# Layer-1 experts: the accumulators are read back and added a quarter at a time inside the following stage

## What was changed

The sums are no longer formed at the end of a layer-1 FFN stage. Its SyncE still issues the 16 reads, but nobody in that stage waits for them: their semaphores and the targets of the third and fourth accumulator (two new SBUF tiles, where the table of rows and the transposed activations served before) outlive the stage. The following stage adds a quarter, takes its statistics and computes its scales (`add_quarter`, `quarter_scales_dve`). In attention, quarter 0 comes ahead of the first chunk, quarter 1 ahead of chunk 2, quarters 2 and 3 after chunks 0 and 2, and VectorE's loop over chunks is unrolled. In the layer-2 FFN, VectorE forms all four quarters one after the other, and ScalarE, no longer VectorE, normalises the tiles; the store of x into the accumulator waits for the fourth quarter. The other call of the layer-2 FFN keeps the old path.

```diff
@@ -45,6 +45,7 @@
         self.ctx = ctx
         self.made = []
         self.pools = []
+        self.older = []
 
     def sig(self, name, ahead=0):
         s = Signal(self.ctx.enter_context(self.nc.semaphore(self.prefix + name)), ahead)
@@ -67,10 +68,17 @@
     def ps(self, name, shape, dt=F32):
         return self.ctx.enter_context(self.nc.psum_tensor(self.prefix + name, shape, dt))
 
+    def clears(self, older):
+
+        self.older = older
+
     def ready(self):
 
         nums = [s.sem.num for s in self.made]
         self.nc.sync.sem_clear(range(min(nums), max(nums) + 1))
+        if self.older:
+            nums = [s.sem.num for s in self.older]
+            self.nc.sync.sem_clear(range(min(nums), max(nums) + 1))
         if self.pools:
             nums = [s.sem.num for s in self.pools]
             self.nc.sync.sem_clear(range(min(nums), max(nums) + 1))
@@ -103,6 +111,8 @@
             return ctx.enter_context(nc.sbuf_tensor(name, shape, dt))
 
         self.pool_dmas = [Signal(ctx.enter_context(nc.semaphore(f"pool_dma{n}")), 0) for n in range(10)]
+        self.acc_even = [Signal(ctx.enter_context(nc.semaphore(f"acc_even{q}")), 0) for q in range(4)]
+        self.acc_odd = [Signal(ctx.enter_context(nc.semaphore(f"acc_odd{q}")), 0) for q in range(4)]
         self.fields = sb("fields", [P, TILES, D + 8])
         self.x = self.fields[:, :, 0:D]
         self.sums = self.fields[:, :, D:D + 6]
@@ -1039,7 +1049,58 @@
             out_product(B - 1)
 
 
-def l1_ffn(core):
+class L1Sums:
+
+
+    def __init__(self, core, s):
+        self.third = s.sb("third", [P, TILES, D])
+        self.fourth = s.sb("fourth", [P, TILES, D])
+        self.acc = [core.x, core.all_xn, self.third, self.fourth]
+        self.even, self.odd = core.acc_even, core.acc_odd
+
+
+def add_quarter(dve, core, sums, q):
+
+    c8 = slice(q * 8, (q + 1) * 8)
+    acc = sums.acc
+    dve.wait_ge(sums.even[q].sem, 32)
+    dve.tensor_tensor(core.x[:, c8, :], core.x[:, c8, :], acc[1][:, c8, :], ALU.add)
+    dve.wait_ge(sums.odd[q].sem, 32)
+    dve.tensor_tensor(acc[2][:, c8, :], acc[2][:, c8, :], acc[3][:, c8, :], ALU.add)
+    dve.drain()
+    dve.tensor_tensor(core.x[:, c8, :], core.x[:, c8, :], acc[2][:, c8, :], ALU.add)
+    dve.drain()
+    for c in (2 * q, 2 * q + 1):
+        new_sums_dve(dve, core, c)
+    dve.drain()
+
+
+def quarter_scales_dve(dve, core, s, q, ln_eps=1e-5):
+
+    c8 = slice(q * 8, (q + 1) * 8)
+    me, mo = core.sums[:, c8, 1], core.sums[:, c8, 4]
+    t0, t1, t2 = (core.ln_t[:, i, c8] for i in range(3))
+    dve.tensor_tensor(t0, me, mo, ALU.add)
+    dve.tensor_tensor(t1, me, mo, ALU.subtract)
+    dve.tensor_tensor(t2, core.sums[:, c8, 2], core.sums[:, c8, 5], ALU.add)
+    dve.drain()
+    dve.tensor_scalar(core.mean[:, c8], t0, 0.5, None, ALU.mult)
+    dve.tensor_tensor(t1, t1, t1, ALU.mult)
+    dve.tensor_scalar(t2, t2, 1.0 / D, ln_eps, ALU.mult, ALU.add)
+    dve.drain()
+    dve.scalar_tensor_tensor(t2, t1, 0.25, t2, ALU.mult, ALU.add).then_inc(s.var_ready.sem, 1)
+    dve.drain()
+
+
+def quarter_scales_pool(pool, core, s):
+
+    for q in range(4):
+        pool.wait_ge(s.var_ready.sem, s.var_ready.past(q))
+        for c in (2 * q, 2 * q + 1):
+            ln_scale_pool(pool, core, s, c)
+
+
+def l1_ffn(core, carried):
     nc, w = core.nc, core.w
     EXPERTS, _, F = w["L1_ffn_w_gate"].shape
     CAP = 64
@@ -1111,7 +1172,7 @@
         gs = s.sb("gs", [F, 2, P])
         hp = s.sb("hp", [F, 2, 2 * P])
         yo = s.sb("yo", [P, RING, D])
-        acc = [core.x, core.all_xn, table_rows[:, :, 0:D], xnt[:, :, :].rearrange("p c (t d) -> p (c t) d", d=D)]
+        acc = carried.acc
         tp = s.ps("tp", [P, 2, CW])
         gu = s.ps("gu", [P, 2, CW])
         ly = s.ps("ly", [P, 2, CW])
@@ -1157,8 +1218,8 @@
         h_done = s.sig("h_done", 2)
         y_done = s.sig("y_done")
         y_kept = s.sig("y_kept", 2)
-        acc_even = [s.sig(f"acc_even{q}") for q in range(4)]
-        acc_odd = [s.sig(f"acc_odd{q}") for q in range(4)]
+        acc_even, acc_odd = carried.even, carried.odd
+        s.clears(acc_even + acc_odd)
         s.ready()
         ROWS = TOKENS + CAP
         table, sums = core.table_dram, core.acc_dram
@@ -1421,17 +1482,6 @@
             with dve.Fori(1, PAIRS // AHEAD - 1) as ring:
                 ring_body(ring * AHEAD, ring)
             ring_body(PAIRS - AHEAD, PAIRS // AHEAD - 1, True)
-            for q in range(4):
-                dve.wait_ge(acc_even[q].sem, 32)
-                c8 = slice(q * 8, (q + 1) * 8)
-                dve.tensor_tensor(core.x[:, c8, :], core.x[:, c8, :], acc[1][:, c8, :], ALU.add)
-                dve.wait_ge(acc_odd[q].sem, 32)
-                dve.tensor_tensor(acc[2][:, c8, :], acc[2][:, c8, :], acc[3][:, c8, :], ALU.add)
-                dve.drain()
-                dve.tensor_tensor(core.x[:, c8, :], core.x[:, c8, :], acc[2][:, c8, :], ALU.add)
-                dve.drain()
-                for c in (2 * q, 2 * q + 1):
-                    new_sums_dve(dve, core, c)
 
         @block.scalar
         def _(act):
@@ -1610,7 +1660,7 @@
             ring_body(PAIRS - AHEAD, PAIRS // AHEAD - 1, True)
 
 
-def l1_attn(core):
+def l1_attn(core, carried):
     nc, w = core.nc, core.w
     BATCHES = CW // N
     CTX_SCALE = 1.0 / (8.0 ** 0.5) / D
@@ -1653,10 +1703,13 @@
             for m, t in wm.items():
                 sp.dma_start(t[:, :], w[f"L1_attn_{m}"]).then_inc(w_loaded.sem, 16)
             sp.dma_start(bias[:, :], w["L1_attn_bo"].partition_broadcast(P)).then_inc(w_loaded.sem, 16)
+            for done in carried.even + carried.odd:
+                sp.wait_ge(done.sem, 32)
+            sp.wait_ge(x_added.sem, x_added.past(CHUNKS - 1))
 
         @block.gpsimd
         def _(pool):
-            ln_scales_pool(pool, core, s)
+            quarter_scales_pool(pool, core, s)
 
         @block.vector
         def _(dve):
@@ -1678,41 +1731,45 @@
                 dve.drain()
                 dve.tensor_scalar(ksum[:, u, :], ksum[:, u, :], CTX_SCALE, None, ALU.mult)
 
-            ln_scales_dve(dve, core, s)
+            def quarter(q):
+                add_quarter(dve, core, carried, q)
+                quarter_scales_dve(dve, core, s, q)
+
+            quarter(0)
             ln_dve(dve, core, s, 0, 0)
             ln_dve(dve, core, s, 1, 1)
             maxima(0)
             keep_v(0, 0)
+            quarter(1)
             ln_dve(dve, core, s, 2, 0)
             invert(0, 0)
             dve.wait_ge(w_loaded.sem, 80)
 
-            def body(c, u, ahead=3):
-                if ahead > 0:
+            for c in range(CHUNKS):
+                u = c % 2
+                if c + 1 < CHUNKS:
                     maxima(c + 1)
                 dve.wait_ge(ctx_done.sem, ctx_done.past(c))
                 dve.tensor_copy(ctxt[:, :, :], cm[:, 0, :, :]).then_inc(ctx_kept.sem, 1)
-                if ahead > 0:
+                if c + 1 < CHUNKS:
                     keep_v(c + 1, 1 - u)
                 dve.wait_ge(mix_done.sem, mix_done.past(c))
                 for b in range(BATCHES):
                     last = dve.scalar_tensor_tensor(mix[:, b, :], cm[:, 1, b, :], ksum[:, u, b:b + 1], bias[:, :], ALU.mult, ALU.add)
                 last.then_inc(mix_kept.sem, 1)
-                if ahead > 2:
+                if c + 3 < CHUNKS:
                     ln_dve(dve, core, s, c + 3, 1 - u)
-                if ahead > 0:
+                if c + 1 < CHUNKS:
                     invert(c + 1, 1 - u)
                 dve.wait_ge(y_done.sem, y_done.past(c))
                 for j in range(CT):
-                    xj = core.x[:, bass.ds(c * CT + j, 1), :]
+                    xj = core.x[:, c * CT + j:c * CT + j + 1, :]
                     last = dve.scalar_tensor_tensor(xj, vp[:, j:j + 1, :], qsum[:, u, j:j + 1], xj, ALU.mult, ALU.add)
                 last.then_inc(x_added.sem, 1)
                 dve.drain()
                 new_sums_dve(dve, core, c)
-
-            each_pair(dve, 0, CHUNKS - 4, body)
-            for c in range(CHUNKS - 4, CHUNKS):
-                body(c, c % 2, CHUNKS - 1 - c)
+                if c in (0, 2):
+                    quarter(c // 2 + 2)
 
         @block.scalar
         def _(act):
@@ -1831,7 +1888,7 @@
         self.beta = s.sb("beta", [P, P])
 
 
-def l2_ffn(core, held=None, near=None):
+def l2_ffn(core, held=None, near=None, carried=None):
     nc, w = core.nc, core.w
     EXPERTS, S, _, _ = w["L2_ffn_W1"].shape
     K = D // S
@@ -1890,7 +1947,7 @@
         xgt = s.sb("xgt", [P, 2, P])
         h = s.sb("h", [P, 2, S, P])
         yo = s.sb("yo", [P, RING, D])
-        acc_b = s.sb("acc_b", [P, TILES, D])
+        acc_b = carried.third if carried else s.sb("acc_b", [P, TILES, D])
         if held:
             raw = {m: s.sb(f"raw_{m}", [P, ob, width]) for m, ob, width, _ in held.mats if m in ("w1", "w2", "w3")}
             for n, m in enumerate(("h1", "h2")):
@@ -1924,6 +1981,8 @@
```

(64 more changed lines are left out.)

## The program it belongs to

```python
logits = x.astype(jnp.float32) @ router_w.T
probs = jax.nn.softmax(logits, axis=-1)
topk_w, topk_ids = jax.lax.top_k(probs, K)
...
y = jnp.einsum('ecf,efd->ecd', h, w_down).reshape(E * C, -1)
contrib = y[safe] * (flat_w * valid.astype(flat_w.dtype))[:, None]
routed = jax.ops.segment_sum(contrib, tok, num_segments=T)
...
return routed + shared
```

```python
def _layernorm(x, axis=-1, eps=1e-05):
    m = jnp.mean(x, axis=axis, keepdims=True)
    v = jnp.var(x, axis=axis, keepdims=True)
    return (x - m) / jnp.sqrt(v + eps)
```

## The kernel as it stood

| | |
|---|---|
| time, median of 3 runs | 2776.68 us (2773.82 to 2778.84) |
| profiled execution: its own time / its span | 2773.5 us / 2771.1 us |
| busy share of the span: PE / DVE / ACT / POOL | 78% / 62% / 39% / 30% |
| granted TensorE clock, mean over the span | 0.859 |
| first layer-1 FFN: SyncE's first read-back issued, VectorE's last statistics begin | 708.32 us, 738.21 us |
| second layer-1 FFN: the same | 970.06 us, 999.41 us |

### Profiler output for the unedited kernel

How to read it: one execution, slowest core, us unless ns; L and a number is a source line. 1 busy time by engine, 2 the same in 40 slices (tenths; PEclk the granted TensorE clock), 3 DMA queues, 4 the chain that set the end, 5 groups by cost and what they waited for, 6 DMA issues and landing times. The chain is left out here.

```text
span 2771.1 us, 43990 instructions
## 1 busy us (share of the span) xinstructions
PE 2161.7 (78%) x13269; PEld 1633.9 (59%) x13269; DVE 1720.5 (62%) x4299; ACT 1071.5 (39%) x2667; POOL 831.4 (30%) x757
## 2 busy tenths in 40 slices
PE   4969959788387721875999733866999899989999
PEld 3965549767275600762555512754888555548887
DVE  5658966563585378822566678706566688855555
ACT  1753317541153110553444213542333266653332
POOL 2645416448215710773000012871000122210000
PEclk9989959875587565987999866987999799999999
DMA  4120001267526691553222291652000233300000
GB/s 160 48 65 1 1 35 48 76 211 155 136 67 198 121 264 46 128 116 78 63 62 62 62 196 31 134 100 66 0 0 10 67 92 96 92 19 8 8 8 8
DMA packets 284004, 217.35 MB, mean 78 GB/s; under 512 B 103139, under 2 KB 254480, under 8 KB 280752
## 3 DMA queue, kind: packets, MB, share of 16 engines
q1 hardware_dynamic: 249648, 181.06, 23.8%
q0 software_dynamic: 34176, 34.09, 7.2%
HBM read 148.95 MB, written 65.17 MB: 77 GB/s over the span
## 5 line engine op out<-in xcount | busy, mean ns | idle before, releaser
L162 POOL TENSOR_TENSOR fields<-ln_t,power 128x4 f32<-128x4 f32 x96 | 98.2, 1053 | 352.2 <-DVE ln_t L155 352.1
L3409 DVE TENSOR_REDUCE s_mx<-s_sa 128x2 f32<-128x512 f32 x256 | 165.4, 685 | 37.8 <-PE s_sa L3559 36.6
L3489 ACT ACTIVATE s_e<-s_sc 128x512 f32<-128x512 f32 x256 | 149.1, 600 | 82.7 <-PE s_sc L3583 79.9
L3155 PE MATMUL s_z<-s_t,s_mix_h 128*128 128x256 f32 x768 | 171.3, 379 | 0.0
L2074 POOL DMA_INDIRECT acc_dram<-s_yo,s_to_i x96 | 152.1, 1584 | 37.4 <-issue 22.6
L2059 POOL DMA_INDIRECT s_xg<-rows_dram,s_from_i x96 | 93.9, 978 | 221.6 <-DVE s_to_i L2193 193.5
L3155 PEld LDWEIGHTS s_z<-s_t,s_mix_h 128*128 128x128 f32 x768 | 145.8, 190 | 20.6 <-issue 1.0
L2411 PE MATMUL s_hu<-s_xgt,s_w 128*128 128x128 f32 x768 | 118.4, 301 | 40.2 <-issue 38.0
L2411 PEld LDWEIGHTS s_hu<-s_xgt,s_w 128*128 128x128 f32 x768 | 100.5, 204 | 50.3 <-issue 46.9
L191 PE MATMUL s_tp<-ident,xn 128*128 128x128 f32 x192 | 39.7, 344 | 108.9 <-DVE xn L181 107.3
L3205 PE MATMUL s_z<-xnt,s_wt_w 128*128 128x512 f32 x256 | 117.2, 612 | 1.5 <-ACT xnt L197 1.5
(11 more groups left out here) (547 smaller groups left out, 5933.6 us busy)
## 6 DMA issues: line engine op xcount, KB each, us to landing
s_w<-in_L_ffn_W_dram SPq DMA_DIRECT2D x96, 256.0 KB, 2.9
s_share<-share_dram SPq DMA_DIRECT2D x32, 512.0 KB, 6.3
acc_dram<-s_zero SPq DMA_DIRECT2D x24, 512.0 KB, 5.9
acc_dram<-fields SPq DMA_DIRECT2D x4, 2048.0 KB, 10.2
fields<-acc_dram SPq DMA_DIRECT2D x16, 512.0 KB, 6.8
table_dram<-s_table_rows SPq DMA_DIRECT2D x2, 3136.0 KB, 11.0
s_wg<-in_L_ffn_w_gate_dram SPq DMA_DIRECT2D x64, 96.0 KB, 2.2
s_wu<-in_L_ffn_w_up_dram SPq DMA_DIRECT2D x64, 96.0 KB, 2.3
```

What stands on the lines that cost most here:

```text
L162: pool.tensor_tensor(core.rstd[:, tiles], core.ln_t[:, 2, tiles], core.power[:, 0:CT], ALU.pow).then_inc(s.scale_ready.sem, 1)
L3155: last = pe.matmul(bank(n)[:, o, :], weights[:, f, o * P:(o + 1) * P], src[:, f, :], start=f == 0, stop=f == HALF - 1)
L3409: dve.tensor_reduce(mx[:, i, t, 2 * pairs:2 * pairs + 2], sa[:, n % 2, :, :], AX.X, ALU.max).then_inc(max_done.sem, 1)
L3489: act.activation(e[:, n % RING, :, :], sc[:, n % 2, :, :], ACT.Exp).then_inc(exp_done.sem, 1)
```

## On the chip

Slower: a run takes 0.66% more time than it did.

| | before | changed kernel |
|---|---|---|
| median | 2775.2 us (6 runs, 2772.51 to 2778.84) | 2792.3 us (6 runs, 2788.35 to 2802.14) |
| profiled execution: span | 2771.1 us | 2793.6 us |
| ratio of the times | | 1.0066, 95% interval 1.0056 to 1.0077 |

The changed kernel is slower by 0.66%, about 17 us more in the medians.

The account below looks back on a forecast made before the run. It took the kernel to be bound, at both ends of a layer-1 FFN, by the read-back and VectorE's additions behind it; about +10 us for attention and +6 us for the layer-2 FFN gave 2793 us, range 2781 to 2802 us.

Parts of the forecast that it names:

- three of the four quarters had been added before the point to which the boundary moves: Layer-1 FFN ends: three quarters, previously added ahead of SyncE's end, would now run behind the boundary with the fourth.
- each boundary moves up by about 10 us: Both layer-1 FFN ends: SyncE's issues still block until 729.2 and 990.9 us, so each boundary comes only about 10 us earlier.
- the way to the other side: Both boundaries: contiguous targets let SyncE issue reads some 12 us sooner, about 2769 us; faster by over 0.2% had chance 0.08.
- attention, quarter costs of 24.5 us of which 4 are hidden: Attention: quarter 0 costs 5.5 us, quarters 1 to 3 19 us, 4 us hidden, boundary gives 10.5 us; about +10 us.
- the layer-2 entry, about 6 us: Layer-2 FFN up to the first ranking round: 22 us of additions against 10 us of normalising VectorE loses; about +6 us.

## Review

### Why the time was right, with two of its steps missed

The changed kernel took 2792.3 us where 2793 was predicted. The direction and its reason held. That the sum came out within about 1 us (16 us predicted, 16.4 us in the trace, 17.1 us in the medians) was luck in part: the two boundaries together moved up by about 8 us more than was counted, and the stages behind them took about 8 us more than was counted (6.9 in attention, 0.9 at the layer-2 entry). The two errors cancelled.

**The main cause.** Before, VectorE added the quarters while the DMA engines still streamed them in, so most of the additions cost nothing: 4.2 us of its work were left when the last read had landed. The change ends the stage as soon as SyncE has issued the reads, which brings the boundary forward by 14.35 and 14.08 us, but VectorE now does nothing for 23 us at each boundary and does all four quarters (5.4 us of additions and statistics each, 6.4 with scales) behind it. Attention then takes 27.4 us longer and the entry of the layer-2 FFN 17.5 us longer: 45.0 us lost against 28.4 us won. The proof is the kernel in which two of the four quarters are again added while the reads stream: it took 2773.7 us, 0.9999 of the kernel before (0.9987 to 1.0011), and so gave back the whole loss, with two quarters, the unrolled loop and ScalarE's normalising still in the following stages. Against the changed kernel its attention was 11.9 us shorter and its layer-2 entry 9.5 us, for boundaries 1.4 and 1.7 us later. With only the FFN ahead of attention handing on its sums the kernel was 0.33% slower (0.21% to 0.44%). In the traces attention carries 13.1 us of the loss and the layer-2 entry 3.4 us.

The prediction said that three of the four quarters had been added before the point to which the boundary moves. In the kernel before it was two: the third was begun at 727.73 us, 1.5 us ahead of SyncE's end. Its sum counted the whole stretch and all four quarters, so this slip changed no term.

**Step: each boundary moves up by about 10 us.** Missed: it was 14.35 and 14.08 us. The prediction took SyncE's end at 729.2 us from the kernel before and kept it, although the change gives the reads a new target. The third accumulator's reads went into 128-element pieces of a wider table; the new target is one contiguous 4 KB a partition. With that SyncE issued all its reads in 17.04 us instead of 20.90. With the new target padded so that its rows are apart again, SyncE needed 20.90 us, each boundary came about 4 us later and the kernel took 2798.6 us, 1.0094 of the kernel before (1.0077 to 1.0110) where the changed kernel took 1.0066. The prediction named such an effect as the way to the other side, with 12 us at each boundary; it was real, but 4 us.

**Step: attention, quarter costs of 24.5 us of which 4 are hidden.** Missed: attention got 27.4 us longer, not 20.5, and nothing of the 24.5 us was hidden: 12.2 us came up to the first chunk's statistics, with quarters 0 and 1, and 15.2 us behind them, with quarters 2 and 3. The costs of the quarters themselves were right (6.42 us from the first addition to the last instruction of the scales on VectorE). Left out was GpSimd's power of quarter 1, for which VectorE waits 1.13 us. And TensorE, busy for nearly all of a chunk before, idles for 5.19 and 5.88 us while VectorE adds quarters 2 and 3, and comes back at the lower clock (0.60 over the 7.9 us behind the first of them), so VectorE waits for it just where it should catch up. The two steps from one chunk's statistics to the next that hold a quarter take 14.22 and 14.07 us against 7.02 and 6.87 before. With 20 unread matmuls in the first pause the clock stayed at 1.0 and its step was 12.86 us: 1.4 us of it were the clock. The rest of what the two steps gained is VectorE's own work on the quarter: TensorE had run out of work and waited for a copy that VectorE makes only behind it.

The Trainium skill states the two levels in "TensorE: Matmul & The Clock Gate", in its part on the HAM clock gate (the activity monitor that sets the clock): 1.2 GHz when idle and 2.4 GHz when busy. The trace agrees: the same two products take 1.22 us behind the pause and 0.61 us with TensorE kept busy by 40 unread matmuls.

**Step: the layer-2 entry, about 6 us.** From VectorE's first instruction to the first ranking round the prediction had 36.6 us, measured 37.54; net of the boundary that is 3.4 us and not 6, because the boundary moved further than thought. The stretch itself was sized nearly right, for a partly wrong reason: ScalarE had 16 tiles left to normalise when the fourth quarter was done, not 8, since VectorE computes the shift of quarter 2 only behind quarter 3. With the shift computed between the additions the stretch was 36.65 us, so that order cost 0.9 us.

**The sum.** The prediction had +10 us for attention and +6 us for the layer-2 FFN, each net of its boundary; the trace has +13.1 at attention's end and +3.4 more at the first ranking round. What comes behind is VectorE's ranking, so the delay stayed, as said.

**What stays open.** With only the FFN ahead of attention changed, the trace has the ranking 12.3 us late and the times say 6 to 12 us, so the share of attention is known from traces better than from times. One or three quarters in the old place were not tried, nor two with the padded target, so how much of the time of the kernel with two quarters is owed to the contiguous target isn't measured. That packets set how long SyncE is blocked is inferred; how many may be under way isn't known.

### What to carry to other kernels

Work that runs while a transfer streams is free only as long as it stays there: ending a stage early pays for the work that can't start yet, not for work that could already have been done in the wait. Before moving work over a boundary, set what VectorE would do in the shadow of the reads against how far the boundary really moves, and look at who holds the barrier (here SyncE's blocked issues). Here two of the four quarters could be added before the barrier fell, with the boundary only 1.4 us later; that cancelled the loss but won nothing over the kernel before, although it also had the contiguous target. And when a change gives a transfer a new target, compare the packets: the same bytes in fewer packets let SyncE go 3.9 us sooner.

### What the runs showed of the hardware

- How long SyncE is held by issuing reads depends on their packets and not on their bytes alone: 16 reads of 512 KB took 20.90 us to issue with about 10,900 packets in the window around them (before and padded) and 17.04 us with 7,331. By the rates of the windows behind, when SyncE was through about 1.8 MB were still to move in the first case and 2.7 MB in the second. The time falls on single issues, up to 4.43 us where most take 0.43.
- A pause of 5.19 us of TensorE between matmuls was followed by a granted clock of 0.60 over the next 7.9 us. With a fill that left 0.84 us idle it stayed at 1.0; with one that left 1.42 us idle it was 0.78 over 7.6 us. What decides between the last two isn't shown.
